# A graph, LSTM and attention kernel: squarings, layernorm scaling and the turn of the state moved between stages and engines

## What was changed

The graph stage becomes one unrolled loop of slots. In slot t TensorE runs the second adjacency product of unit t - 1, a trace and a squaring (all 16 are in the slots now), Wg0 of unit t, the first adjacency product of unit t + 1 and Wg1 of unit t - 1. Layernorm statistics of X are taken by DVE in chunks of eight tiles, half a chunk in a slot, and GpSimd computes the inverse deviation with a power and does the scaling; ScalarE takes the high part with the relu and copies A0, DVE the low part. The norm of the matrix goes through TensorE and not through GpSimd's all-reduce. Loads are reordered, and the later stage's weights are loaded in the turn.

In the LSTM the last window step writes its state whole into Hsum; GpSimd sums the halves of all other nodes into Hsum while the LSTM's last part runs. Two buffers are shared (tc with gg, h32 with go), so ScalarE's O gate waits for the low half of the step before. In the turn TensorE transposes Hsum directly into four banks; DVE adds every fourth unit to X, and for the other three ScalarE copies out of PSUM and GpSimd adds.

```diff
+
+        def rstd_of_chunk(pool, c):
+
+            tiles = slice(c * CHUNK, (c + 1) * CHUNK)
+            pool.wait_ge(ln0_stats.sem, ln0_stats.done(c))
+            nc.gpsimd.tensor_tensor(var[:, tiles], mo0[:, c, VAR, :], eps[:], ALU.add).then_inc(ln0_rstd.sem, 1)
+            pool.wait_ge(ln0_rstd.sem, ln0_rstd.done(c, 1))
+            nc.gpsimd.tensor_tensor(rstd[:, tiles], var[:, tiles], minus_half[:], ALU.pow).then_inc(ln0_rstd.sem, 1)
+            pool.wait_ge(ln0_rstd.sem, ln0_rstd.done(c, 2))
+            nc.gpsimd.tensor_tensor(nmr[:, tiles], mo0[:, c, NMEAN, :], rstd[:, tiles],
+                                    ALU.mult).then_inc(ln0_rstd.sem, 1)
...
-                            sp.dma_start(bg0[:], d["bg0"].to_broadcast([P, D])).then_inc(consts_loaded, 16)
-                            sp.dma_start(cols[:], d["cols"]).then_inc(consts_loaded, 16)
+
+                    sp.dma_start(adjT[:], d["adjT"]).then_inc(adjT_loaded, 16)
+                    x_chunk(0)
+                    sp.dma_start(adj_sb[:], d["adj"]).then_inc(adj_loaded, 16)
+                    sp.dma_start(Wg[:], d["Wg"]).then_inc(gcn_loaded, 16)
+                    sp.dma_start(bg0[:], d["bg0"].to_broadcast([P, D])).then_inc(gcn_loaded, 16)
+                    sp.dma_start(cols[:], d["cols"]).then_inc(gcn_loaded, 16)
+                    for c in range(1, CHUNKS):
+                        x_chunk(c)
...
-                    pool.wait_ge(eig, 3)
-                    nc.gpsimd.partition_all_reduce(norm_all[:], norms[:], P, RMAX).then_inc(eig, 1)
...
+                    def make_u(unit):
+                        pool.wait_ge(ln0_rstd.sem, ln0_rstd.done(unit // 2))
+                        pool.wait_ge(u_lo.sem, u_lo.done(unit - 1))
+                        for k in range(UT):
+                            tile = unit * UT + k
+                            last = nc.gpsimd.tensor_scalar(u32[:, k, :], X[:, tile, :], rstd[:, tile:tile + 1],
+                                                           nmr[:, tile:tile + 1], ALU.mult, ALU.add)
+                        last.then_inc(u_made.sem, 1)
+
+                    def split_w(n):
                         pool.wait_ge(w_hi, n + 1)
                         hi, lo = (w_part(k, n) for k in range(2))
                         nc.gpsimd.tensor_tensor(lo, w_raw_part(n), hi.bitcast(F32), ALU.subtract).then_inc(split, 1)
...
+                    rstd_of_chunk(pool, 0)
+                    make_u(0)
+                    make_u(1)
+                    for t in range(UNITS):
+                        if t % 2 == 0 and t // 2 + 1 < CHUNKS:
+                            rstd_of_chunk(pool, t // 2 + 1)
+                        if t + 2 < UNITS:
+                            make_u(t + 2)
+                        if 0 <= t - W_FIRST < W_PARTS:
+                            split_w(t - W_FIRST)
...
+                    for c in (u_lo, y0_out, h1_lo, a1_lo, y1_out, lo_made, tr_used, ln0_stats):
                         c.start(dve)
 
-                    dve.wait_ge(consts_loaded, 80)
+                    def moments_x(c, halves=(0, 1)):
+                        dve.wait_ge(x_loaded[c], 16)
+                        for half in halves:
+                            for k in range(c * CHUNK + half * UT, c * CHUNK + (half + 1) * UT):
+                                last = nc.vector.bn_stats(bn[:, k, :], X[:, k, :])
+                        if halves[-1] == 1:
+                            last.then_inc(ln0_stats.sem, 1)
+                            dve.wait_ge(ln0_stats.sem, ln0_stats.done(c, 1))
+                            moments_of(dve, bn[:, c * CHUNK:(c + 1) * CHUNK, :], mo0[:, c, :, :], ln0_stats, c, 1)
+
+                    def split_u(unit):
+                        dve.wait_ge(u_hi.sem, u_hi.done(unit))
+                        dve.wait_ge(a0_mm.sem, a0_mm.done(unit - 1))
+                        nc.vector.scalar_tensor_tensor(u[1][:], u32[:], 0.0, u[0][:].bitcast(F32), ALU.max,
+                                                       ALU.subtract).then_inc(u_lo.sem, 1)
...
+                    def split_a1(unit):
...
+                    for t in range(UNITS + 2):
+                        if t >= 2:
+                            take_y1(t - 2)
+                        if t < UNITS:
+                            trace_of(t)
+                            if t + 1 < UNITS:
+                                split_u(t + 1)
+                            make_y0(t)
+                        if 1 <= t <= UNITS:
+                            split_a1(t - 1)
+                        if t < UNITS:
+                            make_h1(t)
+                        if t >= 2:
+                            make_lo(t - 2)
+                        if t // 2 + 2 < CHUNKS:
+                            moments_x(t // 2 + 2, (t % 2,))
...
+                        nc.scalar.activation(u[0][:], u32[:], ACT.Relu).then_inc(u_hi.sem, 1)
+
+                    def take_a0(unit):
+                        act.wait_ge(a0_mm.sem, a0_mm.done(unit))
+                        act.wait_ge(w0_mm.sem, w0_mm.done(unit - 1))
+                        nc.scalar.activation(A0[:], ps[:, PS_A0, :], ACT.Copy).then_inc(a0_out.sem, 1)
...
+                    split_u(0)
+                    act.wait_ge(eig, 7)
+                    sum_squares(0)
+                    take_a0(0)
+                    for t in range(UNITS + 2):
+                        if t + 1 < UNITS:
+                            split_u(t + 1)
+                        if t >= 2:
+                            make_hi(t - 2)
+                        if 1 <= t <= UNITS:
+                            split_a1(t - 1)
+                        if t < UNITS:
+                            make_h1(t)
+                            make_m(t)
+                            sum_squares(t + 1)
+                        if t + 1 < UNITS:
+                            take_a0(t + 1)
+                        if 0 <= t - W_FIRST < W_PARTS:
+                            split_w(t - W_FIRST)
...
+                    pe.wait_ge(eig, 4)
+                    nc.tensor.transpose(ps[0:1, PS_TR, P:2 * P], norm_max[:], ident).then_inc(norm_mm, 1)
+                    pe.wait_ge(eig, 5)
+                    nc.tensor.matmul(ps[:, PS_TR, P:P + 1], ones[0:1, :], norm_all[0:1, :], start=True,
+                                     stop=True).then_inc(norm_mm, 1)
...
+                    for t in range(UNITS + 1):
+                        if t >= 1:
+                            graph_h(t - 1)
+                        if t < UNITS:
+                            trace_of(t)
+                            weights0(t)
+                            square(t)
+                        if t + 1 < UNITS:
+                            graph_u(t + 1)
+                        if t == 1:
+                            pe.wait_ge(g_split, 4)
+                        if t >= 1:
+                            weights1(t - 1)
...
+            Hsum = sb("Hsum", [P, LANES, T, LANE_B], F32, lstm_ctx)
...
+            buf = {n: sb(f"{n}_l", [P, LANES, 512], F32, ctx) for n in names if n not in ("gi", "gf")}
+            for k, n in enumerate(("gi", "gf")):
...
+                            if g == O:
+                                act.wait_ge(h_lo[L].sem, h_lo[L].done(0, splits(n)))
...
+                        if final(n):
+                            go, tc = (v[k].rearrange("p (w b) -> p w b", b=LANE_B) for k in ("go", "tc"))
+                            nc.vector.tensor_tensor(state(Hsum, L, n), go, tc, ALU.mult).then_inc(h_made[L].sem, 1)
+                            return
...
+                    def add_halves(L, n):
+                        pool.wait_ge(h_lo[L].sem, h_lo[L].done(0, splits(last_writer(n))))
+                        hi, lo = (state(H, L, n).bitcast(F32) for H in (Hhi, Hlo))
+                        nc.gpsimd.tensor_tensor(state(Hsum, L, n), hi, lo, ALU.add).then_inc(summed[L].sem, 1)
+
+                    for n in range(NSTEP):
+                        p, _, _, t = STEPS[n]
+                        if p == MAX_SKIP and t < p - 1:
+                            for L in range(LANES):
+                                add_halves(L, n)
...
-                    sum_made.start(pool)
-                    with pool.Fori(0, UNITS // 2) as g:
-                        for s in range(2):
-                            pool.wait_ge(h_turned.sem, h_turned.done(g * 2 + s - 2))
-                            nc.gpsimd.tensor_tensor(h32[:, s, :, :], nodes_of(Hhi, g * 2 + s).bitcast(F32),
-                                                    nodes_of(Hlo, g * 2 + s).bitcast(F32),
-                                                    ALU.add).then_inc(sum_made.sem, 1)
+                    x_summed.start(pool)
+                    for unit in range(UNITS):
+                        if not by_dve(unit):
+                            n = rank(unit, False)
+                            pool.wait_ge(copied.sem, copied.done(n))
```

(127 more changed lines are left out.)

366 lines of the change are left out of this document (161 added, 205 removed).

## What the kernel has to compute

```python
def lstm_last(Wih, Whh, bih, bhh, xs):           # zero state, gates i, f, g, o
    for x_t in steps(xs):
        i, f, gg, o = split(x_t @ Wih.T + h @ Whh.T + bih + bhh, 4)
        c = sigmoid(f) * c + sigmoid(i) * tanh(gg)
        h = sigmoid(o) * tanh(c)
    return h
def L0(x):                                       # x [32, 256, 128]
    h = relu(adj @ (x @ Wg0 + bg0))              # adj [256, 256]
    h = relu(adj @ (h @ Wg1 + bg1))
    for p in (1, 2, 3, 4):
        wins = h[:, :T // p * p].reshape(-1, p, 128)
        h[:, p - 1::p] = lstm_last(Wih[p-1], Whh[p-1], bih[p-1], bhh[p-1], wins)
    return h
def L1(x):                                       # called with L = adjacency = adj
    L_norm = 2 * L / (eigvalsh(L)[-1] + 1e-8) - I
    x1 = relu(layernorm(L_norm @ x @ Wc + bc) * g1 + be1) + x
    o = attention(x1, mask=adj > 0, heads=4) @ Wo + bo
    x2 = layernorm(x1 + o) * g2 + be2
    return layernorm(x2 + gelu(x2 @ W1 + b1) @ W2 + b2) * g3 + be3
x = x + L0(relu(layernorm(x)))
x = x + L1(relu(layernorm(x)))
```

## The kernel as it stood

| | us |
|---|---|
| median of three runs | 937.49 (937.44 to 938.73) |
| the profiled execution's own time | 937.56 |
| its span in the profile | 935.8 |
| loads, nine squarings, first scalings, to about 60 us | 60.0 |
| units of the graph stage, to the LSTM's first matmul | 88.4 |
| LSTM | 264.4 |
| turn, to the next stage's first scaling | 45.9 |
| attention and MLP | 477.1 |

### Its profile

The page is one execution under the profiler, slowest core; times in us unless marked ns, Lnnn a source line. Parts: engine busy times, 40 slices in busy tenths (PEclk is TensorE's granted clock), DMA queues, the critical chain, the costliest instruction groups (busy, mean ns, idle before and its releaser), DMA issues.

```text
span 935.8 us, 20310 instructions
## 1 busy us (share of the span) xinstructions
PE 820.8 (88%) x7056; PEld 655.8 (70%) x7056; DVE 680.8 (73%) x1556; ACT 616.9 (66%) x1270; POOL 336.3 (36%) x358
## 2 busy tenths in 40 slices
PE   2659997899999999967469999999999999997993
PEld 1548885667788877755337777777777777776662
DVE  3548995987777776757536777777777777774996
ACT  1568876976565666523246777777777777775674
POOL 0232210000000000038133555566666666653876
PEclk9989997999999999989779999999999999997997
DMA  8000000000000000000000000000000000000012
GB/s 332 20 0 1 0 0 1 1 0 1 1 1 0 1 1 1 1 0 0 1 1 2 2 2 2 0 0 0 0 0 0 0 0 0 1 2 1 35 67 79
DMA packets 5806, 13.00 MB, mean 14 GB/s; under 512 B 896, under 2 KB 2048, under 8 KB 5504
## 3 DMA queue, kind: packets, MB, share of 16 engines
q1 hardware_dynamic: 5760, 12.41, 3.6%
HBM read 8.21 MB, written 4.19 MB: 13 GB/s over the span
## 4 chain that ended last, share of the span: by engine, by line
PE 13%; POOL 12%; issue 10%; DVE 8%; ACT 7%; POOLq 0%; DVEq 0%; ACTq 0%
PE ps L1438 2%; PE ps L1356 2%; PE ps L1377 2%; ACT prob L1109 2%; POOL rs L967 2%; POOL z L976 2%; PE ps L1411 2%; POOL X L1003 2%; POOL x L978 2%; POOL V L990 2%; ACT probT L1118 2%; ACT z L1090 1%; POOL V L992 1%; DVE bn L1320 1%; DVE y L1316 1%
## 5 line engine op out<-in xcount | busy, mean ns | idle before, releaser
L620 PE MATMUL ps<-Hhi,WX 128*128 128x512 f32 (+2 forms) x460 | 153.1, 399 | 9.2 <-ACT go_l L662 4.7
L733 POOL TENSOR_TENSOR h_sum<-Hhi,Hlo 128x512 f32 x16 | 31.0, 1945 | 284.8 <-PEq L76 281.0
L1109 ACT ACTIVATE prob<-ps,negmax 128x256 f32<-128x256 f32 x256 | 100.6, 488 | 25.0 <-DVE negmax L1235 24.9
L620 PEld LDWEIGHTS ps<-Hhi,WX 128*128 128x128 f32 x460 | 87.7, 191 | 34.2 <-ACT go_l L662 10.9
L1243 DVE TENSOR_TENSOR probT<-ps,probT 128x512 f16<-128x512 f32 x128 | 82.5, 686 | 36.3 <-ACT probT L1118 36.2
L1235 DVE TENSOR_REDUCE negmax<-ps 128x4 f32<-128x1024 f32 x64 | 78.1, 1220 | 24.1 <-PE ps L1411 23.3
L620 PE MATMUL ps<-Hlo,WX 128*128 128x512 f32 (+2 forms) x230 | 90.9, 395 | 0.0
L662 ACT ACTIVATE gi_l<-ps,bias 128x512 f32<-128x512 f32 (+2 forms) x66 | 44.5, 674 | 57.5 <-PE ps L620 55.8
L1438 PEld LDWEIGHTS ps<-V,probT 128*128 128x128 f16 x2560 | 71.1, 96 | 13.6 <-issue 8.6
L1438 PE MATMUL ps<-V,probT 128*128 128x33 bf16 x2560 | 76.2, 178 | 4.7 <-DVE probT L1243 3.7
L620 PE MATMUL ps<-hhi_l,WH 128*128 128x512 f32 (+2 forms) x256 | 73.6, 389 | 3.0 <-DVE hhi_l L709 3.0
(11 more groups left out here) (191 smaller groups left out, 2151.5 us busy)
## 6 DMA issues: line engine op xcount, KB each, us to landing
X<-in_x SPq DMA_DIRECT2D x8, 512.0 KB, 8.9
out<-res SPq DMA_DIRECT2D x16, 256.0 KB, 2.0
W_raw<-in_Wih SPq DMA_DIRECT2D x1, 1024.0 KB, 12.3
W_raw<-in_Whh SPq DMA_DIRECT2D x1, 1024.0 KB, 12.5
rows<-in_rows SPq DMA_DIRECT2D x1, 576.0 KB, 14.9
adj_sb<-in_adj SPq DMA_DIRECT2D x1, 256.0 KB, 2.7
adjT<-in_adjT SPq DMA_DIRECT2D x1, 256.0 KB, 2.9
W<-in_W SPq DMA_DIRECT2D x2, 128.0 KB, 9.0
```

Source lines behind the costliest of these rows:

```text
L620: return nc.tensor.matmul(ps[:, 4 * L + g, 0:N], W[:, w, p - 1, g * P:(g + 1) * P], v, start=start, stop=stop)
L1109: last = nc.scalar.activation(prob[:, s % 2, h, :], scores(s)[:, h, :], ACT.Exp, bias=negmax[:, s % 2, h:h + 1])
```

## A guess before measuring

The prediction took TensorE to bound the first stage's slots, with DVE just under, and DVE the turn. Savings of 8 (first stage) + 15 (turn) - 1 (clock) = 22 us took 937.5 to 915.5 us, range 905 to 929.

## On the chip

The kernel now needs 3.5% less time.

The changed kernel takes 905.38 us (904.27 to 906.09, four runs) against 937.75 us for the kernel before on the same chip: ratio 0.9652, 95% interval 0.9635 to 0.9669, so 3.5% faster. The profiled execution has a span of 904.3 us against 935.8 us.

A forecast was written before the change was run, and what follows sets the result against it.

The forecast's parts named there:

- a slot at 7.15 us: First stage: one squaring per unit, 4.9 us a unit, squaring perhaps 1.8, trace product 0.38; 16 slots make 114 us.
- 140 forecast: First stage, up to the LSTM's first matmul: 20 us, plus 114 of slots, plus about 6 of tail; 8 less than 148.4.
- TensorE sets the slot: First stage: TensorE needs some 7.1 us a slot and DVE stays just under that.
- DVE's estimated 6.8 us a slot: First stage: DVE swaps the copy of A0 for u's low part and batch statistics, about 6.8 us a slot.
- The LSTM at no cost: LSTM: splits fall away at the end, gate O gains a wait, GpSimd is idle for the sums; nothing counted.
- The turn: LSTM's end to the next stage's first scaling: sums and seven squarings gone, 31 us in place of 46, 15 less.
- about 22 us of work: Turn: what is left is DVE's statistics (16 us), four adds, mask and eigenvalue's products, about 22 us, plus statistics tail.
- The 1 us that the forecast set aside: Start of the stage after the turn: TensorE's sparser work may lower its clock, 1 us back.

## Review

### Why the time fell by 32 us and not by 22

**Main cause.** The 16 squarings, nine in the 60 us ahead of the units and seven among the work of the turn, now run inside the graph stage's slots, where each lengthens the mean cadence of a unit by only 1.6 us (4.88 to 6.47 us). The graph stage's first result (A0, the first product with the adjacency) is taken 43.4 us earlier: 30.2 us are the squarings that stood in a row, 8.5 us the rest of the layernorm statistics of all 64 tiles and the first scaling behind them, 4.7 us the rest of the loads and preparations. The squarings' share could hardly be had without taking the statistics in chunks of eight tiles, since the 64 statistics by themselves keep DVE busy for some 17.6 us (64 times 0.275 us, an estimate); no run parts the two. The slots cost 23.9 us more over their 15 intervals, and the LSTM starts 19.2 us earlier. With the sums of the state out of the way as well, the turn falls from 45.9 to 26.6 us. 12.3 of the turn's 19.3 us come back when those sums are put back there; the other 7 us, with the seven squarings gone and the additions to X on GpSimd, were not tested one by one. Against the 38.5 us of both stages stands an LSTM that is 8.2 us longer.

**The forecast of 915.5 us missed 905.4 us by a term of the sum.** It put a slot at 7.15 us: a unit's 4.9 us, 1.8 for a squaring and 0.38 for the trace, which make 7.08, rounded up. Measured are 6.47 us on average, 11 us less over 16 slots, which is the whole of that stage's miss (129.2 us for the LSTM's start, 140 forecast); a start 3 us earlier and a tail 3 us longer than forecast cancel. In the steady slots, 6.41 us from one to the next, the parts are 4.53 us for the unit's own matmuls, 1.73 for the squaring with what it holds up behind it, and 0.15 for the trace. So half of the miss, 0.37 us, is the unit, 0.23 the trace, 0.07 the squaring and 0.07 the rounding. For the trace the forecast used a single group's busy time, which holds the last matmul's run-out.

The unit was misread because TensorE was shown busy 19.88 of 20 us before, and the forecast took the cadence for its work. A unit took 4.96 us once in step, of which the matmuls' own spacing accounts for 4.5 us. Writing out the loops left 4.94 us, leaving out GpSimd's part of the low half, which shortens DVE's longest operation from about 1.5 to 1.1 us, left 4.85 us, and both left 4.81 us. So a third of the gap was those two, and 0.3 us a unit stayed, mostly waits ahead of the two products with the weights for results that go from TensorE over ScalarE or DVE and back. In the new order a squaring stands where the results travel. That the squaring hides these waits is read from the two timelines; no run adds TensorE work to the old order.

**TensorE sets the slot: right, but DVE and GpSimd are level with it in most of them.** With half of each squaring left out the mean cadence fell from 6.47 to 6.08 us. All of that came from the six intervals outside the slots in which the LSTM's weights are split as well; in the nine around those the cadence stayed at 6.44 us for 6.47. DVE's estimated 6.8 us a slot was too much: it was busy 14.11 of 15 us in the stretch from 60 to 75 us, 6.1 us a slot, part of it stretched by GpSimd. A shorter squaring alone would gain little more there.

**The LSTM at no cost: wrong.** The forecast moved the sums under the LSTM because GpSimd was idle there, and looked for a cost only in ScalarE's new wait at the LSTM's output gate. That wait costs nothing that shows: the LSTM's first 46 tanhs of a cell are within 0.4 us of before. The sums cost 9.8 us. With the sums replaced by writes of zeros the LSTM took 262.7 us, with the sums moved back to the turn 262.8 us, and with them in place 272.6 us. Twelve sums were busy for 18.6 us and DVE's operations beside them, on the chain of the recurrent steps, took up to 1.77 us in place of 0.4 to 0.7. The kernel before had the same collision on a small scale: its write of the low half started behind GpSimd's subtraction and ended late by somewhat less than the overlap, for example 1.42 us long with 0.46 us of overlap, where it takes 1.02 to 1.13 us with the subtraction left out. The Trainium skill, "SBUF — State Buffer", section "Who interferes with whom", says that a DVE instruction with two SBUF inputs contends with a GpSimd instruction that reads SBUF and not with one that only writes it, and the page's summary of rules says that the second to come blocks fully. The traces agree on who is held up: DVE's additions with one input in PSUM keep 0.68 to 0.69 us beside GpSimd, operations with two inputs in SBUF are stretched, and zeros written by GpSimd stretched none (they are shorter too, 0.53 us, so reading and length aren't parted by that run). They don't show a full block: a sum and a product passed in 1.56 us, where the 1.24 us of a sum and the 0.62 us of a product one after the other make 1.86. A cast with a single input was held up as well, 1.33 us for 0.39.

**The turn: a little better than forecast, with another engine in front.** 26.6 us against 31. The forecast left the turn to DVE at about 22 us of work; DVE was busy 21.0 us, as forecast, but GpSimd, whose additions to X it had not counted, paced the larger part, and DVE ended it with 20 statistics from 420.4 to 424.3 us. The additions:

```profile
407.05 11.61 POOL L844 TENSOR_TENSOR X<-turned,X 128x512 f32<-128x512 f32 x9 [78.99 <-ACT turned L910]
```

Nine additions follow each other without a gap, 1.29 us apiece. The gain there isn't free, though: putting the twelve sums back made the turn 12.3 us longer and the LSTM 9.8 us shorter. By the ratios to the kernel before on each chip, the whole kernel was then 0.8% slower, so the net gain lies between 2.5 and some 7.5 us. The 1 us that the forecast set aside for a lower clock at the start of the last stage was not lost: in its first three stretches of 10 us the granted clock was 0.67, 0.50 (all of it at the 1.2 GHz level) and 0.90 in both kernels.

**The misses have opposite signs.** The slots came 11 us shorter than forecast, the turn 4 us, the last stage 2 us (it differs by as much between traces of kernels that share it), and the LSTM 8 us longer: 9 to 10 us shorter together, the amount by which the time is below 915.5 us. It lay at the low edge of the range, 905 to 929 us. That it lay inside is luck, since without the loss in the LSTM, which the forecast didn't have, it would have lain below.

### What to carry to other kernels

An engine that is shown busy all the time may still have room (here 0.46 us in 4.96): compare the spacing of its instructions inside a group with the spacing between groups before taking the cadence for work, leave the first intervals out of a mean cadence, and put independent work where results travel to other engines and back. Here an idle GpSimd was not free beside a chain of DVE operations with two SBUF inputs; look for operands in PSUM, or place its reads where DVE isn't on the chain, and count a move only net of that. The serial chain of 16 squarings, spread one link to a slot of a longer loop, cost 1.45 us a link in the steady slots (6.41 less 4.96), no more than its own matmuls, and freed the time that it had spent alone.

### What the runs showed of the hardware

- DVE and GpSimd took turns, operation by operation. In a row of five GpSimd sums of 1.56 us, four DVE operations in a row took 1.68, 1.33, 1.58 and 1.68 us, though alone they take 0.39 to 0.63 us: about one for each sum. The sums were 1.56 us apart instead of 1.23.
- The same GpSimd addition of 128x512 took a median of 1.947 us where neighbouring elements of both inputs lie 64 bytes apart (the turn of before), and 1.244 us where 16 elements lie side by side (the sums put back in the turn). The Trainium skill, "GPSIMD Engine Reference", section "Performance pitfalls for Q7 kernels", gives about 50% more for SBUF reads with a step over 8 bytes; 1.947 / 1.244 = 1.57 is near it.
- GpSimd's power on 128x8 took 1.64 us and its scaling of 128x128 by two column vectors 0.45 us where nothing was in its way, 0.71 us on average in the slots.
